# A decoder layer on one core: cross-attention's two layer norms move from VectorE to ScalarE

## The chip, the cores and the metric

The kernel runs on one core of one Trainium2 chip, in one launch. The metric is the device time of that launch in microseconds (us). Before the change it is 2805.99 us in the median of three runs (2805.66 to 2807.43).

## The reference

A post-norm decoder layer on x of 4 x 512 rows of 1024 columns, in float32:

- x = layernorm(x + self-attention(x)), with latent attention of 32 heads;
- x = layernorm(x + cross-attention(x, context)), with a context of 64 rows of 256 columns per batch, 32 query heads and 8 key heads of 32 columns, and an additive mask;
- x = layernorm(x + feed-forward(x)), with dynamic quantisation.

The change touches the first two layer norms, which the kernel computes in its cross-attention stage. For each row, layernorm(v) = (v - mean(v)) / sqrt(var(v) + 1e-5), without weights.

## The kernel before

The program has three parts, each behind a barrier of all engines: self-attention (two halves of two batches, up to about 2166 us), cross-attention (to about 2523 us) and feed-forward. Only the second changes.

Cross-attention works on 16 tiles of 128 rows. Each engine has its own instruction stream, written out by hand as a function `step` that is called for steps 0 to 21 or so (the helper `iterations`, line 824: eight steps written out, eight in a hardware loop of two rounds of four, some more behind it). In step t each engine works on several tiles at once, at a lag: `live(ts, lag)` (line 835) says that tile t - lag exists. Engines meet by semaphores, and within an engine the order of the text is the order of execution. In the order in which a tile n goes through:

- SyncE loads the mask rows and the tile of x + self-attention, `yin` (lines 847 and 850; the second waits until the first norm of the tile before the last is done, `a_x1`).
- VectorE makes the statistics of the first norm in step n (`stats`, line 1012: two BATCH_NORM_STATS2, an aggregate, and a one-column addition of 1e-5 at line 1021). GpSimd makes `rstd1`, a power of -0.5 on one column (line 1129).
- In step n + 1 VectorE makes `x1`, the first normalised tile, with one TENSOR_SCALAR (line 1058: subtract the mean, multiply by `rstd1`), between its second and third split of probabilities. It waits for `rstd1` and until the residual addition of tile n - 4 has read that slot of `x1`. PE turns `x1` (line 917), ScalarE copies the turned tile rounded (line 979), VectorE makes the rest (line 1005, `lo`), PE makes the scores (line 894), ScalarE copies them to `lg` (line 958).
- In step n + 2 GpSimd adds the mask (line 1117), VectorE takes the maximum (line 1073). In step n + 3 GpSimd subtracts the maximum (line 1122) and ScalarE takes the exponential (line 990).
- In step n + 4 PE turns the probabilities (line 872), ScalarE copies them rounded (line 971), VectorE makes the rest, PE multiplies with the values (line 879), ScalarE copies the result `avT` (line 954), PE turns it (line 886), VectorE scales it (`outputs`, lines 1027 and 1030), and GpSimd adds it to `x1` in two halves, `x2r` (line 1135).
- In step n + 5 VectorE makes the statistics of the second norm, in step n + 6 GpSimd `rstd2` (line 1126), behind that step's mask addition and subtraction, and VectorE `x2o`, the second normalised tile (line 1084). SyncE stores it in step n + 7 (line 853).

GpSimd's order within a step is: mask addition, subtraction of the maximum, `rstd2`, `rstd1`, the two residual additions. ScalarE's is: four copies of turned probabilities, two of the turned `x1`, two value copies, two score copies, the exponential, two value copies, two score copies. In every fourth step from step 4 on, the value block of the next batch is rounded on ScalarE (line 975) and split on VectorE (line 1005 with tile `vb`), and at the end of steps 4, 8 and 12 the key block is rounded on ScalarE (line 998) and split on VectorE (line 1041).

Of the kernel before, what the change touches and what calls it, by code (L numbers as in the profile page):

```python
# [10 lines left out]
F32 = mybir.dt.float32  # L11
# [93 lines left out]
def decoder_program(nc, x, xT, wdn, wqp, wqr, wvp, rope_tab, ident_in, cmask_in, ctx_in, ctxT, mask4, wg_in, wu_in, wd_in,  # L105
# [23 lines left out]
    with ctx:  # L129
# [670 lines left out]
        mv1, mv2 = sb("mv1", [P, 2], F32), sb("mv2", [P, 2], F32)  # L800
        ve1, ve2 = sb("ve1", [P, 1], F32), sb("ve2", [P, 1], F32)
        rstd1, rstd2 = sb("rstd1", [P, 1], F32), sb("rstd2", [P, 1], F32)

        bc_g, bc_u = sb("bc_g", [P, DM], F32), sb("bc_u", [P, DM], F32)
        bc_i, bc_sg, bc_su = (sb(n, [P, FF], F32) for n in ("bc_i", "bc_sg", "bc_su"))
# [29 lines left out]
        def live(t, lag):  # L835

            return 0 <= t - lag < NB

        with nc.Block() as block:
# [110 lines left out]
            @block.scalar  # L950
            def _(act):
                def values_out(n, q):
                    act.wait_ge(xv_done, n * 4 + q + 1)
                    nc.scalar.copy(avT[:, q % 2, :], ps[:VCOL, BV + q % 2, :]).then_inc(xv_out, 1)

                def scores_out(n, s, q):
                    act.wait_ge(xs_done, n * 4 + q + 1)
                    nc.scalar.activation(
                        lg[:, s, SEQ * q:SEQ * q + SEQ].rearrange("p (r k t) -> p k r t", r=REP, k=2),
                        ps[:, BS + q % 2, :].rearrange("p (k r t) -> p k r t", r=REP, k=2), ACT.Copy,  # L960
                        scale=1.0 / XD ** 0.5).then_inc(xs_out, 1)

                def step(r, s, ts):
                    t = 4 * r + s
                    n1, n4 = t - 1, t - 4
                    if ts == 4:
                        act.wait_ge(s_store, 16 * (Y_STORES * HALVES + 1))
                    if live(ts, 4):
                        for q in range(4):
                            act.wait_ge(xpT_done, n4 * 4 + q + 1)  # L970
                            nc.scalar.copy(xpT[0][:, 4 * q:4 * q + 4, :], ps[:, BT + q % 2, :].rearrange(
                                "p (k s) -> p k s", k=4)).then_inc(xpT_hi, 1)
                    if live(ts, 4) and s == 0:

                        nc.scalar.copy(vb[:, 0], vb_raw[:, r - 1]).then_inc(xvb_hi, 1)
                    if live(ts, 1):
                        for q in range(2):
                            act.wait_ge(x1T_done, n1 * 2 + q + 1)
                            nc.scalar.copy(x1T[0][:, 4 * q:4 * q + 4, :], ps[:, BS + q, :].rearrange(
                                "p (k s) -> p k s", k=4)).then_inc(x1T_hi, 1)  # L980
                    for half in range(2):
                        if live(ts, 4):
                            values_out(n4, 2 * half)
                            values_out(n4, 2 * half + 1)
                        if live(ts, 1):
                            scores_out(n1, (s + 3) % 4, 2 * half)
                            scores_out(n1, (s + 3) % 4, 2 * half + 1)
                        if half == 0 and live(ts, 3):
                            act.wait_ge(xsub, t - 2)
                            nc.scalar.activation(lg[:, (s + 1) % 4, :], lg[:, (s + 1) % 4, :], ACT.Exp).then_inc(xexp, 1)  # L990
                    if live(ts, 0) and s == 0:

                        if ts == 0:
                            act.wait_ge(kv_raw, 16 * BATCHES * (REP + 2))
                            act.wait_ge(kb_zero, 2)
                        for h in range(REP):
                            rows = slice(XD * h, XD * h + XD)
                            last = nc.scalar.copy(kb[0][rows, :, CTX * h:CTX * h + CTX], kc_raw[rows, r])
                        last.then_inc(xk_hi, 1)
                iterations(act, step, 4, 2)  # L1000

            @block.vector
            def _(dve):
# [5 lines left out]
                    sl = slice(4 * q, 4 * q + 4)  # L1009
                    lo(xpT[1][:, sl, :], ps[:, BT + q % 2, :].rearrange("p (k s) -> p k s", k=4), xpT[0][:, sl, :], xpT_lo)  # L1010

                def stats(src, st, mv, ve, s_stat, s_mean, s_var, n):

                    for k in range(2):
                        last = nc.vector.bn_stats(st[:, k, :], src[:, SEQ * k:SEQ * k + SEQ])
                    last.then_inc(s_stat, 1)
                    dve.wait_ge(s_stat, n + 1)
                    nc.vector.tensor_scalar(carry[:], halfneg[:], 1.0, None, ALU.mult)
                    nc.vector.bn_aggr(mv[:], st[:].rearrange("p a b -> p (a b)")).then_inc(s_mean, 1)
                    dve.wait_ge(s_mean, n + 1)  # L1020
                    nc.vector.tensor_scalar(ve[:], mv[:, 1:2], EPS, None, ALU.add).then_inc(s_var, 1)

                def outputs(n, q):
# [21 lines left out]
                def step(r, s, ts):  # L1045
# [5 lines left out]
                    if live(ts, 4):  # L1051
                        probs_lo(n4, 0)
                        probs_lo(n4, 1)
                    if live(ts, 1):
                        dve.wait_ge(a_rstd, t)
                        if ts >= 5:
                            dve.wait_ge(xres, t * 2 - 8)
                        nc.vector.tensor_scalar(x1[:, (s + 3) % 4, :], yin[:, (s + 1) % 2, :], mv1[:, 0:1], rstd1[:],
                                                ALU.subtract, ALU.mult).then_inc(a_x1, 1)
                    if live(ts, 4):  # L1060
                        probs_lo(n4, 2)
                        probs_lo(n4, 3)
# [12 lines left out]
                    if live(ts, 0):  # L1075
                        dve.wait_ge(y_ld[s % 2], (t - s % 2) * 8 + 16)
                        if ts >= 1:
                            dve.wait_ge(a_x1, t)
                        stats(yin[:, s % 2, :], st1, mv1, ve1, a_stat, a_mean, a_var, t)
                    if live(ts, 6):  # L1080
                        dve.wait_ge(d_rstd, t - 5)
                        if ts >= 8:
                            dve.wait_ge(x2_st[s % 2], (t - 6 - s % 2) * 8)
                        nc.vector.tensor_scalar(x2o[:, s % 2, :], x2r[:, s % 2, :], mv2[:, 0:1], rstd2[:],
                                                ALU.subtract, ALU.mult).then_inc(d_x2, 1)
                    if live(ts, 4):
                        if ts > 4:
                            dve.wait_ge(xres, n4 * 2)
# [2 lines left out]
                    if live(ts, 5):  # L1091
                        dve.wait_ge(xres, t * 2 - 8)
                        if ts >= 6:
                            dve.wait_ge(d_x2, t - 5)
                        stats(x2r[:, (s + 1) % 2, :], st2, mv2, ve2, d_stat, d_mean, d_var, t - 5)
                    if live(ts, 4):
                        outputs(n4, 2)
                        outputs(n4, 3)
# [5 lines left out]
            def _(pool):  # L1104
# [6 lines left out]
                def step(r, s, ts):  # L1111
                    t = 4 * r + s
                    if live(ts, 2):
                        l3 = lg[:, (s + 2) % 4, :].rearrange("p (h t) -> p h t", t=CTX)
                        pool.wait_ge(xs_out, t * 4 - 4)
                        pool.wait_ge(mk_ld[(s + 2) % 4], (t - 2 - (s + 2) % 4) * 4 + 16)
                        nc.gpsimd.tensor_tensor(l3, l3, mk[:, (s + 2) % 4, :].unsqueeze(1).broadcast_to([P, XHEADS, CTX]),
                                                ALU.add).then_inc(xmask, 1)
                    if live(ts, 3):
                        l3 = lg[:, (s + 1) % 4, :].rearrange("p (h t) -> p h t", t=CTX)  # L1120
                        pool.wait_ge(xmax, t - 2)
                        nc.gpsimd.tensor_tensor(l3, l3, mx[:, (s + 1) % 2, :].unsqueeze(2).broadcast_to([P, XHEADS, CTX]),
                                                ALU.subtract).then_inc(xsub, 1)
                    if live(ts, 6):
                        pool.wait_ge(d_var, t - 5)
                        nc.gpsimd.tensor_tensor(rstd2[:], ve2[:], halfneg[:], ALU.pow).then_inc(d_rstd, 1)
                    if live(ts, 0):
                        pool.wait_ge(a_var, t + 1)
                        nc.gpsimd.tensor_tensor(rstd1[:], ve1[:], halfneg[:], ALU.pow).then_inc(a_rstd, 1)
                    if live(ts, 4):  # L1130
                        for k in range(2):
                            if k == 0 and ts >= 6:
                                pool.wait_ge(d_x2, t - 5)
                            pool.wait_ge(xav_out, (t - 4) * 4 + 2 * k + 2)
                            nc.gpsimd.tensor_tensor(x2r[:, s % 2, SEQ * k:SEQ * k + SEQ], x1[:, s, SEQ * k:SEQ * k + SEQ],
                                                    av[:, SEQ * k:SEQ * k + SEQ], ALU.add).then_inc(xres, 1)
# [312 lines left out]
```

## Time and profile before

| what | us |
|---|---|
| median of three runs (lowest, highest) | 2805.99 (2805.66, 2807.43) |
| span of the profiled execution | 2804.6 |
| PE busy in the span | 2528.3 (90%) |
| VectorE (DVE) busy | 1869.6 (67%) |
| ScalarE (ACT) busy | 1483.1 (53%) |
| GpSimd (POOL) busy | 572.2 (20%) |

Of the profiled execution the span is given, from its first to its last recorded instruction, and no other time. Busy time is an average over three stages with different limits, so the stage that the change touches has to be read by itself. PE is the matrix engine (TensorE), PEld its weight loads; DVE is VectorE, ACT is ScalarE, POOL is GpSimd, SP is SyncE.

### The profile page before, as it was taken

The page shows a single profiled execution, that of the slowest core. Times are in us where ns is not written, and L with a number is a line of the kernel's source. Part 1 is how long each engine was busy: PE and PEld are TensorE (multiplying, and loading weights), DVE is VectorE, ACT ScalarE, POOL GpSimd, SP SyncE. Part 2 cuts the span into 40 slices and gives each one's busy share as a digit, 9 for nine tenths or more (in the row PEclk, how much of TensorE's full clock was granted, in tenths as well). Part 3 has the DMA queues.
Part 4 walks back from the last instruction along what each step waited for, and adds up shares of the span by engine and source line. Part 5 has one row for each costly group of instructions (what it writes and reads, how often), then busy time and mean ns, then how long its engine had stood idle before and what let it go on. Part 6 is the DMA issues. An engine that isn't in the chain of part 4 may idle for free. (4 is left out here: it accounts for less than half of the span.)

```text
span 2804.6 us, 41064 instructions
## 1 busy us (share of the span) xinstructions
PE 2528.3 (90%) x13296; PEld 2145.9 (77%) x13296; DVE 1869.6 (67%) x3506; ACT 1483.1 (53%) x3221; POOL 572.2 (20%) x356
## 2 busy tenths in 40 slices
PE   8799999999999999879999999999998475656987
PEld 6688888888888887668888888888887454445775
DVE  3466666666666665346666666666665799977987
ACT  3565656655566554356565665655653354444221
POOL 0110000100101000010010110101100556556654
PEclk9899999999999999889999999999999677777999
DMA  4122211112212212421111111111112231112231
GB/s 194 43 75 100 79 68 68 68 68 74 83 68 77 102 62 91 168 70 45 50 56 53 61 44 44 50 65 62 44 41 107 92 111 47 46 53 90 98 105 75
DMA packets 92140, 210.12 MB, mean 75 GB/s; under 512 B 16177, under 2 KB 36913, under 8 KB 89137
## 3 DMA queue, kind: packets, MB, share of 16 engines
q1 hardware_dynamic: 89872, 200.96, 20.1%
q10 hardware_dynamic: 2208, 8.39, 0.7%
q8 instruction: 34, 0.56, 0.1%
q14 instruction: 26, 0.21, 0.0%
HBM read 138.02 MB, written 71.30 MB: 75 GB/s over the span
## 5 line engine op out<-in xcount | busy, mean ns | idle before, releaser
L581 PE MATMUL ps<-wvo,outT 128*128 128x512 f32 x3072 | 737.9, 396 | 3.5 <-DVE outT L683 3.5
L581 PEld LDWEIGHTS ps<-wvo,outT 128*128 128x128 f32 x3072 | 570.0, 188 | 132.2 <-issue 15.4
L721 DVE TENSOR_TENSOR y<-ps,y 128x512 f32<-128x512 f32 x512 | 353.8, 691 | 252.0 <-PE ps L581 236.8
L631 ACT ACTIVATE prob<-ps,nmax 128x512 f32<-128x512 f32 (+3 forms) x512 | 267.7, 525 | 277.3 <-DVE nmax L712 273.5
L761 POOL TENSOR_TENSOR r_turn<-r_turn,sin 128x512 f32<-128x512 f32 x64 | 82.5, 1289 | 1200.6 <-ACT r_turn L623 1200.6
L522 PE MATMUL ps<-cq,wabs 128*128 128x512 f32 x1152 | 305.8, 411 | 11.5 <-DMA wabs<-keep_q 6.7
L652 ACT ACTIVATE prob<-prob,rinv 128x512 f32<-128x512 f32 (+3 forms) x512 | 246.1, 552 | 121.3 <-DVE rinv L734 121.3
L591 PEld LDWEIGHTS ps<-pT,kv 128*128 128x128 f32 x1536 | 246.0, 188 | 30.7 <-issue 7.8
L712 DVE TENSOR_REDUCE nmax<-ps 128x1 f32<-128x512 f32 (+3 forms) x512 | 251.5, 491 | 20.1
L591 PE MATMUL ps<-pT,kv 128*128 128x512 f32 (+3 forms) x1536 | 262.1, 320 | 0.0
L522 PEld LDWEIGHTS ps<-cq,wabs 128*128 128x128 f32 x1152 | 214.1, 195 | 52.9 <-DMA wabs<-keep_q 7.1
L683 DVE TENSOR_TENSOR pT<-ps,pT 128x512 fp32r<-128x512 f32 (+1 forms) x384 | 206.3, 592 | 14.2 <-ACT pT L610 14.2
L511 PE MATMUL ps<-ident,prob 128*128 128x128 f32 x1280 | 168.4, 280 | 21.6 <-ACT prob L652 21.6
L610 ACT CAST pT<-ps 128x512 fp32r<-128x512 f32 (+1 forms) x384 | 173.9, 533 | 2.9 <-PE ps L511 2.9
L683 DVE TENSOR_TENSOR outT<-ps,outT 128x512 fp32r<-128x512 f32 x128 | 88.5, 691 | 119.9 <-ACT outT L660 118.0
L545 PE MATMUL ps<-kvT,qlat 128*128 128x512 f32 (+3 forms) x512 | 165.4, 323 | 0.0
L547 PE MATMUL ps<-kr,q_rope 128*128 128x512 f32 (+3 forms) x512 | 165.2, 323 | 0.0
L546 PE MATMUL ps<-kvT,qlat 128*128 128x512 f32 (+3 forms) x512 | 164.7, 322 | 0.0
L544 PE MATMUL ps<-kvT,qlat 128*128 128x512 f32 (+3 forms) x512 | 158.3, 309 | 7.1 <-DVE q_rope L683 7.1
L548 PE MATMUL ps<-kr,q_rope 128*128 128x512 f32 (+3 forms) x512 | 164.2, 321 | 0.0
L612 ACT CAST qlat<-ps 128x512 fp32r<-128x512 f32 x128 | 75.2, 587 | 165.9 <-PE ps L522 165.9
L623 ACT COPY r_turn<-r_raw 32x512 f32<-32x512 f32 x256 | 158.1, 618 | 3.8
(155 smaller groups left out, 4452.7 us busy)
## 6 DMA issues: line engine op xcount, KB each, us to landing
keep_o<-wvo SPq DMA_DIRECT2D x64, 512.0 KB, 3.6
wvo<-keep_o SPq DMA_DIRECT2D x64, 512.0 KB, 4.3
wv_raw<-wvp SPq DMA_DIRECT2D x16, 1152.0 KB, 6.8
keep_q<-wabs SPq DMA_DIRECT2D x64, 192.0 KB, 1.9
wabs<-keep_q SPq DMA_DIRECT2D x64, 192.0 KB, 2.4
wq_raw<-wqp SPq DMA_DIRECT2D x16, 512.0 KB, 7.0
y<-x SPq DMA_DIRECT2D x2, 4096.0 KB, 23.0
yin<-y_dram SPq DMA_DIRECT2D x16, 512.0 KB, 3.4
```

Source lines behind the costliest of these rows:

```text
L511: last = nc.tensor.transpose(ps[:, TB0 + c // SEQ, c % SEQ:c % SEQ + P], prob[:, PCOL[i] + P * j:PCOL[i] + P * j + P], ident[:])
L522: last = nc.tensor.matmul(ps[:, PB0 + bank, :], wabs[wi][:, h, k, :], cq[xi][:, bq, k, :], start=(k == 0 and c == 0), stop=(k == KQ - 1 an ...
L545: nc.tensor.matmul(out, qlat[0][:, hm, rows], kvT[1][:, bm, keys], start=False, stop=False)
L547: nc.tensor.matmul(out, q_rope[:, hm, rows], kr[0][:, bm, keys], start=False, stop=False)
L581: last = nc.tensor.matmul(ps[:, PB0 + bank, :], outT[oi][:, bo, hh, P * i:P * i + P], wvo[wi][:, hh, SEQ * h:SEQ * h + SEQ], start=(hh == ...
L591: last = nc.tensor.matmul(ps[:, PB0 + bank, P * j:SEQ], kv[ki][:, b, j, :], pT[pi][:, TCOL[j]:TCOL[j] + TLEN[j]], start=(j == 0 and c == 0 ...
L610: nc.scalar.copy(pT[0][:, c:c + w], ps[:, TB0 + bank, 0:w]).then_inc(pT_hi, 1)
L631: nc.scalar.activation(prob[:, PCOL[i]:PCOL[i] + P * (i + 1)], ps[:, bk, c0:c0 + P * (i + 1)], ACT.Exp, bias=nmax[:, i:i + 1], accum_out=r ...
L652: nc.scalar.activation(prob[:, c:c + w], prob[:, c:c + w], ACT.Copy, scale=rinv[:, i:i + 1]).then_inc(norm_done, 1)
L683: nc.vector.tensor_tensor(dst, src, hi.bitcast(F32), ALU.subtract).then_inc(done, 1)
L712: nc.vector.tensor_reduce(nmax[:, i:i + 1], ps[:, bk, c0:c0 + w], AX, ALU.max, negate=True).then_inc(neg_max, 1)
L721: nc.vector.tensor_tensor(dst, ps[:, PB0 + bank, :], dst, ALU.add).then_inc(drained[bank], 1)
```

## The change

ScalarE computes both normalised tiles as one activation each, out = 1 * (scale * in + bias) with the function Identity, where scale is `rstd` and bias is -mean * `rstd`, one value per row. VectorE, which made them, now makes the negated mean `nm` in `stats` (a one-column product ahead of the addition of 1e-5). GpSimd makes the bias `shift`, a one-column product behind each root, for which it waits for its own root. The counters `a_rstd` and `d_rstd` rise by two for a tile. On ScalarE the first norm stands behind the four copies of turned probabilities, the second behind the copies of the turned `x1` and ahead of the value copies. ScalarE gets two more steps behind the loop. SyncE's stream is unchanged.

```diff
+        nm1, nm2 = sb("nm1", [P, 1], F32), sb("nm2", [P, 1], F32)
+        shift1, shift2 = sb("shift1", [P, 1], F32), sb("shift2", [P, 1], F32)
...
             @block.scalar
...
+                    if live(ts, 1):
+                        act.wait_ge(a_rstd, 2 * t)
+                        if ts >= 5:
+                            act.wait_ge(xres, t * 2 - 8)
+                        nc.scalar.activation(x1[:, (s + 3) % 4, :], yin[:, (s + 1) % 2, :], ACT.Identity,
+                                             bias=shift1[:], scale=rstd1[:]).then_inc(a_x1, 1)
                     if live(ts, 4) and s == 0:
 
                         nc.scalar.copy(vb[:, 0], vb_raw[:, r - 1]).then_inc(xvb_hi, 1)
...
+                    if live(ts, 6):
+                        act.wait_ge(d_rstd, 2 * t - 10)
+                        if ts >= 8:
+                            act.wait_ge(x2_st[s % 2], (t - 6 - s % 2) * 8)
+                        nc.scalar.activation(x2o[:, s % 2, :], x2r[:, s % 2, :], ACT.Identity,
+                                             bias=shift2[:], scale=rstd2[:]).then_inc(d_x2, 1)
                     for half in range(2):
                         if live(ts, 4):
                             values_out(n4, 2 * half)
...
-                iterations(act, step, 4, 2)
+                iterations(act, step, 6, 2)
...
-                def stats(src, st, mv, ve, s_stat, s_mean, s_var, n):
+                def stats(src, st, mv, nm, ve, s_stat, s_mean, s_var, n):
...
+                    nc.vector.tensor_scalar(nm[:], mv[:, 0:1], -1.0, None, ALU.mult)
                     nc.vector.tensor_scalar(ve[:], mv[:, 1:2], EPS, None, ALU.add).then_inc(s_var, 1)
...
-                    if live(ts, 1):
-                        dve.wait_ge(a_rstd, t)
-                        if ts >= 5:
-                            dve.wait_ge(xres, t * 2 - 8)
-                        nc.vector.tensor_scalar(x1[:, (s + 3) % 4, :], yin[:, (s + 1) % 2, :], mv1[:, 0:1], rstd1[:],
-                                                ALU.subtract, ALU.mult).then_inc(a_x1, 1)
...
-                    if live(ts, 6):
-                        dve.wait_ge(d_rstd, t - 5)
-                        if ts >= 8:
-                            dve.wait_ge(x2_st[s % 2], (t - 6 - s % 2) * 8)
-                        nc.vector.tensor_scalar(x2o[:, s % 2, :], x2r[:, s % 2, :], mv2[:, 0:1], rstd2[:],
-                                                ALU.subtract, ALU.mult).then_inc(d_x2, 1)
...
             @block.gpsimd
...
                         nc.gpsimd.tensor_tensor(rstd2[:], ve2[:], halfneg[:], ALU.pow).then_inc(d_rstd, 1)
+                        pool.wait_ge(d_rstd, 2 * t - 11)
+                        nc.gpsimd.tensor_tensor(shift2[:], rstd2[:], nm2[:], ALU.mult).then_inc(d_rstd, 1)
                     if live(ts, 0):
                         pool.wait_ge(a_var, t + 1)
                         nc.gpsimd.tensor_tensor(rstd1[:], ve1[:], halfneg[:], ALU.pow).then_inc(a_rstd, 1)
+                        pool.wait_ge(a_rstd, 2 * t + 1)
+                        nc.gpsimd.tensor_tensor(shift1[:], rstd1[:], nm1[:], ALU.mult).then_inc(a_rstd, 1)
```

## Rows read from the trace of the kernel before

**Rows 1.** Busy time by stretch: us, then per engine; PEclk, DMA share, GB/s.

```profile
core 0: us, PE busy (x) PEld busy (x) DVE busy (x) ACT busy (x) POOL busy (x), PEclk, DMA share, GB/s
2166.00:2523.50 357.50, 205.08 (x1216) 164.59 (x1216) 294.78 (x452) 163.90 (x260) 203.08 (x99) 0.73 0.21 74
2364.60:2368.50 3.90, 3.87 (x13) 2.91 (x14) 3.03 (x5) 1.76 (x3) 3.88 (x2) 0.50 0.40 137
2370.30:2373.90 3.60, 3.60 (x32) 3.05 (x31) 3.46 (x11) 3.51 (x6) 1.19 (x2) 1.00 0.09 38
```

**Rows 2.** Groups by line: count, busy us, mean ns, idle before and releaser.

```profile
L1058 DVE TENSOR_SCALAR x<-yin,mv,rstd 128x1024 f32<-128x1024 f32 x16 | 56.8, 3548 | 3.9 <-POOL rstd L1129 2.1 <-POOL x2r L1135 1.8
```

**Rows 3.** Timeline of an ordinary step: start us, us, engine, line, idle before.

```profile
2359.42 4.52 POOL L1117 TENSOR_TENSOR lg<-lg,mk 128x2048 f32<-128x2048 f32 x1
...
2359.51 4.98 DVE L1058 TENSOR_SCALAR x<-yin,mv,rstd 128x1024 f32<-128x1024 f32 x1 [0.21 <-POOL x2r L1135]
2363.88 4.09 POOL L1122 TENSOR_TENSOR lg<-lg,mx 128x2048 f32<-128x2048 f32 x1
...
2367.91 0.58 ACT L954 COPY avT<-ps 66x512 f32<-66x512 f32 x1 [0.69 <-PE ps L879]
2367.93 0.55 POOL L1126 TENSOR_TENSOR rstd<-ve,halfneg 128x1 f32<-128x1 f32 x1
...
2371.04 1.91 ACT L990 ACTIVATE lg<-lg 128x2048 f32<-128x2048 f32 x1
...
2372.85 1.05 ACT L954 COPY avT<-ps 66x512 f32<-66x512 f32 x2
...
2373.79 1.09 ACT L958 ACTIVATE lg<-ps 128x512 f32<-128x512 f32 x2
...
2376.61 1.27 POOL L1135 TENSOR_TENSOR x2r<-x,av 128x512 f32<-128x512 f32 x1 [1.55 <-DVE av L1030]
...
2377.84 4.52 POOL L1117 TENSOR_TENSOR lg<-lg,mk 128x2048 f32<-128x2048 f32 x1
```

**Rows 4.** Timeline of the run-in, steps 3 to 5.

```profile
2198.03 4.97 DVE L1058 TENSOR_SCALAR x<-yin,mv,rstd 128x1024 f32<-128x1024 f32 x1 [0.66 <-POOL rstd L1129]
...
2214.61 3.45 DVE L1058 TENSOR_SCALAR x<-yin,mv,rstd 128x1024 f32<-128x1024 f32 x1
...
2227.11 1.91 ACT L990 ACTIVATE lg<-lg 128x2048 f32<-128x2048 f32 x1
...
2232.66 4.51 POOL L1117 TENSOR_TENSOR lg<-lg,mk 128x2048 f32<-128x2048 f32 x1
```

**Rows 5.** Timeline of the step behind the key split, step 9.

```profile
2314.80 4.50 POOL L1117 TENSOR_TENSOR lg<-lg,mk 128x2048 f32<-128x2048 f32 x1
...
2315.64 9.62 DVE L1041 TENSOR_TENSOR kb<-kc_raw,kb 32x512 fp32r<-32x512 f32 x4 [2.14 <-ACT kb L998]
...
2327.80 1.91 PE L917 MATMUL ps<-ident,x 128*128 128x128 f32 x8
...
2328.05 0.58 ACT L971 CAST xpT<-ps 128x512 fp32r<-128x512 f32 x1 [0.27 <-PE ps L872]
...
2340.99 4.51 POOL L1117 TENSOR_TENSOR lg<-lg,mk 128x2048 f32<-128x2048 f32 x1
```

**Rows 6.** Timeline of a step with the value split, step 8.

```profile
2300.95 2.65 DVE L1005 TENSOR_TENSOR vb<-vb_raw,vb 128x264 fp32r<-128x264 f32 x1
```

**Rows 7.** Timeline of the run-out, steps 17 to 21.

```profile
2489.42 1.91 ACT L990 ACTIVATE lg<-lg 128x2048 f32<-128x2048 f32 x1 [5.27 <-POOL lg L1122]
...
2496.05 3.61 POOL L1122 TENSOR_TENSOR lg<-lg,mx 128x2048 f32<-128x2048 f32 x1
...
2519.62 0.81 DVE L1084 TENSOR_SCALAR x2o<-x2r,mv,rstd 128x1024 f32<-128x1024 f32 x1 [0.66 <-POOL rstd L1126]
```

**Rows 8.** Groups by line, shapes apart, over the whole span.

```profile
L652 ACT ACTIVATE prob<-prob,rinv 128x512 f32<-128x512 f32 x128 | 92.8, 725 | 121.3 <-DVE rinv L734 121.3
L765 POOL TENSOR_TENSOR r_sum<-r_sum,r_turn 128x512 f32<-128x512 f32 x64 | 82.8, 1294 | 10.1 <-POOL r_turn L761 9.2 <-DVE y L721 0.3
L1021 DVE TENSOR_SCALAR ve<-mv 128x1 f32<-128x1 f32 x32 | 4.9, 153 | 1.1
L295 ACT ACT_TABLE_LOAD x1 | 1.3, 1283 | 5.6 <-PEq L217 5.6
```

More of the change, by code:

```diff
@@ L1078, in step @@
                             dve.wait_ge(a_x1, t)
-                        stats(yin[:, s % 2, :], st1, mv1, ve1, a_stat, a_mean, a_var, t)
-                    if live(ts, 6):
-                        dve.wait_ge(d_rstd, t - 5)
-                        if ts >= 8:
-                            dve.wait_ge(x2_st[s % 2], (t - 6 - s % 2) * 8)
-                        nc.vector.tensor_scalar(x2o[:, s % 2, :], x2r[:, s % 2, :], mv2[:, 0:1], rstd2[:],
-                                                ALU.subtract, ALU.mult).then_inc(d_x2, 1)
+                        stats(yin[:, s % 2, :], st1, mv1, nm1, ve1, a_stat, a_mean, a_var, t)
                     if live(ts, 4):
@@ L1094, in step @@
                             dve.wait_ge(d_x2, t - 5)
-                        stats(x2r[:, (s + 1) % 2, :], st2, mv2, ve2, d_stat, d_mean, d_var, t - 5)
+                        stats(x2r[:, (s + 1) % 2, :], st2, mv2, nm2, ve2, d_stat, d_mean, d_var, t - 5)
                     if live(ts, 4):
```

## The prediction

> **What bounds the kernel now.** I read the busy time by stretch first, because the change touches one stage only: cross-attention with its two layer norms, 357.5 us of the 2804.6 us span. In it VectorE is busy 294.8 us (82%), PE 205, GpSimd 203, ScalarE 164, at a mean PE clock of 0.73 [rows 1]. VectorE is the engine to look at, and the groups by line say why: the first normalisation (line 1058) takes 3.55 us in the mean for 1024 columns [rows 2], while the second, with the same shape, takes 0.81 us [rows 7]. The timeline of one step shows the cause: line 1058 starts 0.09 us after GpSimd's mask addition and ends 0.55 us after it, at 4.98 us, so it was held by GpSimd [rows 3]. Ten of its 16 executions are held so, one for a part; five are short.
>
> I count steps from mask addition to mask addition, as that closes the loop: mask (step t), subtraction, square roots, residual addition (step t), mask (step t+1). An ordinary step takes 18.42 us [rows 3], and there are six near 18.4; the three that split the value block take 20.0 to 20.3; two of the three steps behind the key split take 26.19 [rows 5] and the first, without a second norm, 25.45 [rows 4] (steps whose end has no row: the same reading further along the timeline). ScalarE does not wait for GpSimd's square root: its value copies start at 2367.91, 0.02 us before the root does [rows 3].
>
> **The change, part by part.** VectorE loses both normalisations and gains two one-column products per step, each 0.15 us by the one-column addition beside it [rows 8]. In an ordinary step that is 4.98 + 0.81 - 0.3 = 5.5 us off VectorE, so VectorE, with under 13 of 18.4 us left, no longer bounds the step. The gain is what the next bound leaves of it.
>
> The next bound is new, and made by program order. ScalarE now executes the second normalisation ahead of the value copies, the score copies and the exponential of the same step, and waits there for a bias which GpSimd makes behind its mask addition and its subtraction. Behind ScalarE wait PE (turning the values), VectorE (outputs) and GpSimd's residual addition, which ends the step. That loop, from the mask's start:
> - Root's start: 2367.93 - 2359.42 = 8.51 us [rows 3]. The subtraction inside takes 4.09 us where the held VectorE operation gets in between, 3.61 us without one [rows 3, 7]. With the normalisation off VectorE I take 0.48 off: 8.03.
> - Root 0.55 [rows 3]. Then GpSimd waits for itself: 9.2 us over 64 times, 0.14 us [rows 8]. The one-column product has no row. Its ends: below, nothing; above, the root's 0.55, also one column. The two widths of GpSimd addition, 512 in 1.27 and 2048 in 4.52 [rows 3], extrapolate to 0.2 at one column, which I take: 8.92, and with 0.05 for the semaphore 8.97.
> - The activation of 1024 columns with scale and bias by row. Nearest rows: 512 columns with a scale by row 0.725 [rows 8], 2048 columns of exponential 1.91 [rows 3]; the line between gives 1.12, and 0.1 for the second operand makes 1.2 (ends 1.0 and 1.4). Neighbours on ScalarE overlap by 0.1, so the value copies start at 10.07, against 8.49 now (2367.91 - 2359.42).
> - Two value copies 0.94 (2373.79 - 2372.85) and two score copies 1.09 less the overlap [rows 3]: the exponential starts at 12.0. Nothing else is late there: PE had time to make scores and values.
> - From the exponential to the next mask, with VectorE not in the way: 2232.66 - 2227.11 = 5.55 [rows 4], a step of the run-in that has no second norm.
>
> Sum 17.56 us, against 18.42: a gain of 0.84, not 5.5. Bounds from the ends above: 17.2 to 18.1.
>
> In a value-split step VectorE's split of the value block reads SBUF twice and is held too: 2.65 us across the subtraction's end [rows 6]. In the changed kernel it comes while the mask addition runs, gets in after it, and costs the subtraction some 0.4: 17.95, against 20.1, so 2.15 less. If it is let in only after the subtraction, the step is about 1.5 longer.
>
> Behind the key split VectorE is held across mask and subtraction for 9.62 us [rows 5] before and after the change. The first normalisation then ran at once, ahead of PE's turn at 2327.80; now it stands on ScalarE behind the last probability copy (2328.05), ends at 2328.55 + 1.2, and PE turns some 2.05 us later [rows 5]. VectorE bounds the rest of that step and has lost 0.81 and gained 0.15. So +1.4 twice, and +2.2 in the first, which had no second norm to lose: +5.0 (ends +3 and +7).
>
> Run-in, up to the mask at 2232.66: two held operations go, 4.97 and 3.45 us [rows 4], each replaced by 1.2 + 0.34 on the same chain: -5.3. The first two norms were not held and get 0.7 longer each; the second also goes behind ScalarE's score copies; the value split there comes free some 1.6 earlier. I take -4 (ends -6 and -2).
>
> Run-out, past the mask of the last score tile: ScalarE was waiting for the subtraction and began the exponential at its end [rows 7]. Now root 0.55, wait 0.14, product 0.2, activation 1.1 and two value copies 0.94 stand between: +2.9 in each of two steps, less some 0.3 that other work hides in the second. The next gives +0.3. The last two norms, then alone on the chain, pay 0.34 + 0.39 each (1.2 for the 0.81 of [rows 7]): 1.6 with the rest. Together +7.5 (ends +5 and +9).
>
> At nothing: the loads of the norm's input and the stores of its output. SyncE waits for the same two counters, which now rise earlier in the step (the first norm by M + 3 instead of M + 5.1, M the mask's start), and no queue gets an instruction more. If they rose later, the loads would come late for the statistics, which have over 2 us to spare before ScalarE needs them; the stores would hold nothing up before the stage's end.
>
> Sum: 6 x 0.84 + 3 x 2.15 = 11.5 less in nine steps, 4 less in the run-in, 5.0 more behind the key splits, 7.5 more in the run-out: -3.0 us. The profiled span is 2804.6, and no time of that execution beyond the span is given; the median of the runs, 2805.99, lies 1.4 above it. I carry the difference over: 2803.0 us. A measurement here can tell about 0.2%, 5.6 us, from no change.
>
> Against the change speaks a rule of the Trainium skill (ScalarE: Activation LUTs, Rules for kernel authors): additions and multiplications belong on VectorE rather than ScalarE. By the two rows alone, 0.81 against an estimated 1.2 for 32 operations, it would cost 12.5 us if each were on the path. The trace agrees only where VectorE is not held: that is what the run-out and key-split terms are.
>
> **The rivals.** *PE at half clock in its second burst (slower).* PE's clock stood at 0.50 (1.2 GHz) for 3.9 us after its idle time and at 1.00 (2.4 GHz) from the turning of the values on [rows 1]: it rose in one unbroken stretch of products. In the changed kernel some 2 to 4 us of idling, in wait for ScalarE's second norm, lie between first and second half of that stretch. If the clock falls there, values and scores of the second half, 3.1 of the 3.60 us at full clock [rows 1], double; 0.5 of that hides beside the copies: +2.6 per step. One step in two gives 2815, all nine 2826. For it: the clock did fall between steps. Against: it fell there in a longer pause, that of the held normalisation (4.98) with the copies on either side. It decides from about four slow steps.
>
> *The wait does not bind (faster).* If value copies were not held by the second norm, the exponential would follow the subtraction's end, 8.1, and a step would take 8.1 + 5.55 = 13.7: nine steps save 6 x 4.7 + 3 x 6.4 = 47, in all 2767. Only program order speaks against it, but ScalarE executes in order.
>
> *Table loads (slower).* If the new function shared no table with the exponential, each step would switch twice; one switch lies on the loop. The row of a switch has 1.28 us [rows 8]: 15 steps, +19, 2822. The Trainium skill (ScalarE: Activation LUTs, Table sets: the hidden batching unit) has identity in every set, so no load; no run yet shows it.
>
> *The value split is let in only behind the subtraction:* 4 x 1.5 = +6, 2809.
>
> **How the numbers follow.** The forecast (2795 to 2810 of its own, from the ends of its terms) has 0.64: 0.23 faster by over 0.2%, 0.38 within, 0.03 slower, since -5.6 lies inside its ends. Half clock 0.22 (0.18 slower, 0.04 within); table loads 0.04, slower; value split 0.05 (0.04 within, 0.01 slower); no binding wait 0.05, faster. Together 0.28 faster, 0.46 within, 0.26 slower. The range goes from the forecast's lower end, 2795, to half clock in most steps, 2821; outside it lie the wait that does not bind and half clock in all.
>
> **What would show it.** Right: ordinary steps near 17.6 us; ScalarE idle before the second norm, ended by GpSimd's product, some 4 us a step; the subtraction at 3.6; VectorE waiting for PE before its outputs; the steps behind the key split over 27; the run-out 7 longer. Wrong: ordinary steps under 17 or over 18.5, value products at half clock behind the second norm, the product over 0.6 us, a table load between norm and exponential.

## The result, and the profile after the change

The changed kernel takes 2810.36 us in the median of 20 runs (2808.84 to 2813.47), against 2806.24 for the kernel before in 20 runs on the same chip (2804.98 to 2808.47): ratio 1.0015, 95% interval [1.0008, 1.0021]. It is slower by 4.1 us. That is inside the range given and within 0.2%, but on the other side of the forecast, 2803.0. The profiled execution took 2809.6 us, its span is 2807.8, 3.2 more than before.

By stretch the change did what it says. The view of busy time, for the cross-attention stage of the changed kernel:

```profile
core 0: us, PE busy (x) PEld busy (x) DVE busy (x) ACT busy (x) POOL busy (x), PEclk, DMA share, GB/s
2166.90:2526.70 359.80, 209.90 (x1216) 165.20 (x1216) 230.09 (x452) 197.69 (x293) 200.13 (x132) 0.78 0.20 73
```

VectorE lost 65 us of busy time in this stage (294.8 to 230.1) and ScalarE got 34 more (163.9 to 197.7), but the stage did not get shorter [rows 1]. The groups by line of the same stretch, shapes apart, say where the new work waits:

```profile
L979 ACT ACTIVATE x<-yin,shift,rstd 128x1024 f32<-128x1024 f32 x16 | 19.9, 1241 | 7.7 <-POOL shift L1136 7.6
L993 ACT ACTIVATE x2o<-x2r,shift,rstd 128x1024 f32<-128x1024 f32 x16 | 19.8, 1240 | 52.9 <-POOL shift L1131 52.9
...
L1131 POOL TENSOR_TENSOR shift<-rstd,nm 128x1 f32<-128x1 f32 x16 | 3.2, 198 | 1.3
L1136 POOL TENSOR_TENSOR shift<-rstd,nm 128x1 f32<-128x1 f32 x16 | 3.0, 190 | 1.3
```

An activation takes 1.24 us and a product on GpSimd 0.19 to 0.20. The first norm hardly waits (7.7 us in all), while the second waits 52.9 us for the product behind GpSimd's mask addition and subtraction. The timeline of step 7 (start us, us, engine, line, idle before) answers to [rows 3]:

```profile
2274.30 4.55 POOL L1120 TENSOR_TENSOR lg<-lg,mk 128x2048 f32<-128x2048 f32 x1
...
2278.80 3.63 POOL L1125 TENSOR_TENSOR lg<-lg,mx 128x2048 f32<-128x2048 f32 x1
...
2282.38 0.55 POOL L1129 TENSOR_TENSOR rstd<-ve,halfneg 128x1 f32<-128x1 f32 x1
...
2283.01 0.19 POOL L1131 TENSOR_TENSOR shift<-rstd,nm 128x1 f32<-128x1 f32 x1
2283.24 1.24 ACT L993 ACTIVATE x2o<-x2r,shift,rstd 128x1024 f32<-128x1024 f32 x1 [3.54 <-POOL shift L1131]
...
2284.39 1.04 ACT L956 COPY avT<-ps 66x512 f32<-66x512 f32 x2
...
2285.09 0.92 PE L888 MATMUL ps<-ident,avT 66*128 66x66 f32 x8 [2.75 <-ACT avT L956]
...
2285.82 1.98 PE L881 MATMUL ps<-xpT,vb 128*66 128x512 f32 x6
...
2286.30 1.92 ACT L1004 ACTIVATE lg<-lg 128x2048 f32<-128x2048 f32 x1
...
2287.60 2.76 PE L896 MATMUL ps<-kb,x1T 128*128 128x256 f32 x12
...
2293.20 4.54 POOL L1120 TENSOR_TENSOR lg<-lg,mk 128x2048 f32<-128x2048 f32 x1
```

Down to the exponential, 12.0 us behind the mask's start, this is the loop of the prediction. What follows is not: scores in 2.76 us, and 18.90 us to the next mask instead of 17.56. The step ahead of it, step 6, has the same lines and the same pause of PE in front of them, but products at full speed; its end is the first line above, 17.54 us behind its own mask:

```profile
2256.76 4.54 POOL L1120 TENSOR_TENSOR lg<-lg,mk 128x2048 f32<-128x2048 f32 x1
...
2267.54 0.92 PE L888 MATMUL ps<-ident,avT 66*128 66x66 f32 x8 [2.75 <-ACT avT L956]
...
2268.27 1.60 PE L881 MATMUL ps<-xpT,vb 128*66 128x512 f32 x6
...
2269.70 1.53 PE L896 MATMUL ps<-kb,x1T 128*128 128x256 f32 x12
```

The busy time of PE by stretch in step 7 (stretch, us, PE busy, PEclk, DMA share, GB/s) shows why: the clock fell to 0.50 (1.2 GHz) 1.8 us after PE had begun again behind its pause.

```profile
core 0: us, PE busy (x), PEclk, DMA share, GB/s
2282.30:2285.10 2.80, 0.05 (x2) 1.00 0.00 0
2285.10:2286.90 1.80, 1.75 (x13) 0.97 0.76 297
2286.90:2290.10 3.20, 3.20 (x15) 0.50 0.04 7
```

Read step by step from mask to mask, with the stage from GpSimd's first instruction in it to its first in the next (2166.77 to 2523.52 before, 2167.07 to 2526.66 after), the change of 2.84 us is made up so:

| part of the stage | before, us | after, us | change | forecast |
|---|---|---|---|---|
| run-in, to the mask of step 5 | 65.89 | 61.92 | -4.0 | -4 |
| three steps behind a key split | 77.83 | 83.56 | +5.7 | +5.0 |
| six ordinary steps | 110.38 | 110.55 | +0.2 | -5.0 |
| three value-split steps | 60.33 | 53.39 | -6.9 | -6.5 |
| run-out | 42.32 | 50.17 | +7.9 | +7.5 |

Of the six ordinary steps two took 17.54 and 17.55 us, and four 18.64 to 19.01.

### The profile page after: what moved, and what is told of

It is laid out like the page before. It is cut to its first block and busy times, and to the rows that moved or that the text cites. A ratio compares the mean times of both kernels' runs of the same rounds, so it can differ in the third digit from the quotient of the medians.

```text
span 2807.8 us, 41166 instructions
## 1 busy us (share of the span) xinstructions
PE 2534.0 (90%) x13296; PEld 2146.2 (76%) x13296; DVE 1806.6 (64%) x3506; ACT 1516.9 (54%) x3253; POOL 568.7 (20%) x388
```

## The experiments

Nine kernels, timed on three chips, each against the kernel before on its own chip; the medians of before were 2806.68, 2806.2 and 2807.38 us. Where an interval is given, it is that of the ratio to the kernel before. A difference from the changed kernel is one between medians that need not come from the same chip; the kernels before lie within 1.2 us of each other. Step times and timelines are those of one profiled execution of each kernel.

**Is it the second norm's place, and which norm pays?** Three variants of the changed kernel.

Second norm behind the exponential on ScalarE, instead of ahead of the value copies:

```diff
-                    if live(ts, 6):
-                        act.wait_ge(d_rstd, 2 * t - 10)
...
                             nc.scalar.activation(lg[:, (s + 1) % 4, :], lg[:, (s + 1) % 4, :], ACT.Exp).then_inc(xexp, 1)
+                        if half == 0 and live(ts, 6):
+                            act.wait_ge(d_rstd, 2 * t - 10)
...
```

> The changed kernel with the second norm's activation moved behind the exponential in ScalarE's order; the computation is the same. Theory (ScalarE's wait for GpSimd's bias closes the step's loop): the exponential follows the subtraction's end, some 8.1 us after the mask's start, and the norm adds 1.15 behind it, so a step comes to 15 to 16 us instead of 17.6 to 19.0; the run-out gives back 3 to 4 us; in all 20 to 30 us under the changed kernel, about 2783. Rival (the PE clock or VectorE bounds the step whatever ScalarE waits for): within 4 us of the changed kernel, 2806 to 2812.

Measured 2792.69 us (2791.51 to 2793.89), ratio 0.995 [0.9937, 0.9964]: 17.7 under the changed kernel. In the timeline of step 6 of this kernel the exponential no longer waits for the second norm:

```profile
2266.72 1.91 ACT L998 ACTIVATE lg<-lg 128x2048 f32<-128x2048 f32 x1
...
2268.52 1.23 ACT L1003 ACTIVATE x2o<-x2r,shift,rstd 128x1024 f32<-128x1024 f32 x1
```

It starts 8.5 us behind the mask's start (2258.22) instead of 12.0, and the ordinary steps take 15.65 to 16.95, 13.4 less over six. So the wait did bind, by program order alone. The run-out gives back 3.8, as expected. The gain in all is smaller than expected: the three value-split steps still take 17.3 to 17.5, those behind the key split 27.8, 28.6 and 28.5, and the norm now stands ahead of the second pair of value copies with its own 1.24 us.

First norm on ScalarE, second back on VectorE:

```diff
-                        nc.scalar.activation(x2o[:, s % 2, :], x2r[:, s % 2, :], ACT.Identity,
-                                             bias=shift2[:], scale=rstd2[:]).then_inc(d_x2, 1)
...
+                        nc.vector.tensor_scalar(x2o[:, s % 2, :], x2r[:, s % 2, :], mv2[:, 0:1], rstd2[:],
+                                                ALU.subtract, ALU.mult).then_inc(d_x2, 1)
```

> Half of the change: the first norm on ScalarE with its bias from GpSimd, the second on VectorE as before; the computation is the same. Theory: the held VectorE operation goes and no wait on ScalarE comes, so the step is the subtraction's end (8.1) plus 5.55, if VectorE's 13 to 14 us of work let it: 14 to 15 us a step, run-out as before, steps behind the key split 2 us longer; 30 to 40 us under the kernel before, 2766 to 2776. Rival (taking work off VectorE is worth little whatever else is done): within 6 us of the kernel before.

Measured 2780.88 us (2777.76 to 2782.45), ratio 0.9909 [0.9894, 0.9924]: faster than both kernels, though some 5 us over the upper end expected. The ordinary steps take 15.7 to 16.2 and not 14 to 15, which is some 0.7 to 1.2 over in each of six; the steps behind the key split, at 27.7 to 28.5, are about 2 longer than before, as expected.

Second norm on ScalarE, first back on VectorE:

```diff
-                        nc.scalar.activation(x1[:, (s + 3) % 4, :], yin[:, (s + 1) % 2, :], ACT.Identity,
-                                             bias=shift1[:], scale=rstd1[:]).then_inc(a_x1, 1)
...
+                        nc.vector.tensor_scalar(x1[:, (s + 3) % 4, :], yin[:, (s + 1) % 2, :], mv1[:, 0:1], rstd1[:],
+                                                ALU.subtract, ALU.mult).then_inc(a_x1, 1)
```

> The other half: the second norm on ScalarE with its bias from GpSimd, the first on VectorE as before, held by GpSimd; the computation is the same. Theory: all of the cost and none of the gain: ordinary steps 18.1 to 18.6, value-split steps near 20, run-out 7 to 8 us longer, so 5 to 10 us over the kernel before, 2811 to 2816. Rival (the second norm's move costs nothing, the loss lies in the first norm's): within 3 us of the kernel before.

Measured 2808.69 us (2806.32 to 2810.52), ratio 1.0007 [0.9998, 1.0016]: 2.0 over before, under the 2811 to 2816 expected and inside the time of the rival. Read by parts, the rival fails all the same. The groups by line of this kernel:

```profile
L1068 DVE TENSOR_SCALAR x<-yin,mv,rstd 128x1024 f32<-128x1024 f32 x16 | 55.9, 3493 | 3.0 <-POOL rstd L1135 2.1 <-POOL x2r L1141 0.7 <-issue 0.2
...
L987 ACT ACTIVATE x2o<-x2r,shift,rstd 128x1024 f32<-128x1024 f32 x16 | 19.9, 1243 | 31.6 <-POOL shift L1132 31.6
```

The held first norm is as long as before [rows 2]. Its run-out is 49.56 us, 7.2 over before, so nearly all of the changed kernel's +7.9 there is the second norm's. What was not expected is a gain elsewhere that pays back more than half of it: 2.4 in six ordinary steps (17.95 to 18.05) and 1.6 in the steps behind a key split (25.4 to 25.5); why was not followed up.

Taken together: the first norm alone gives -25.8 us, the second alone +2.0, both +4.1. On top of the first the second costs 29.5 us (2810.36 against 2780.88), some fifteen times what it costs alone; 5.9 of that are half clock, by the idle products below. While VectorE holds the step, most of ScalarE's wait hides beside it; with VectorE out of the way it is the bound.

**Is it PE's clock that makes four of six ordinary steps long?** Idle products between the first and the second half, whose result nothing reads; first 16 in each ordinary step, then also 8 in each value-split step.

```diff
                         scores(n1, 0)
                         scores(n1, 1)
+                    if live(ts, 6) and live(ts, 1) and s >= 2:
+                        for k in range(16):
+                            nc.tensor.matmul(ps[:, BO + 1, REP * VCOL:SEQ], x1T[0][:, 0, :], kb[0][:, 0, 0:SEQ - REP * VCOL],
+                                             start=True, stop=True)
```

> The changed kernel with 16 idle products on PE (into PSUM columns that nothing reads) behind the first half of the scores, in the ordinary steps alone (6, 7, 10, 11, 14 and 15); the computation is the same. Theory (four of the six ordinary steps take 18.6 to 19.0 us and not 17.55 because PE's clock falls while PE waits for ScalarE's second norm): the clock stays at 1.00 through the second half of the values and scores, all six come to 17.5 to 17.6, in all 4 to 6 us under the changed kernel. Rival (those steps are long for another reason, or the clock does not depend on the pause): no step changes, within 1.5 us of the changed kernel, or longer by the filler where it delays the turning of the values.

Measured 2808.83 us (2805.54 to 2811.29), ratio 1.0008 [0.9999, 1.0017]. All six ordinary steps took 17.53 to 17.64 us: there the clock was the cause. But the three value-split steps, 17.72 to 17.85 in the changed kernel, rose to between 19.05 and 19.16, since now the clock fell there, and the time fell by 1.5 only where 4 to 6 were expected. In step 8 the scores of the first half had run faster than in the changed kernel (2.08 us for 2.76), so PE came sooner to its wait and paused for 1.48 us in place of 0.79. PE by stretch in step 8 of this kernel:

```profile
core 0: us, PE busy (x), PEclk, DMA share, GB/s
...
2304.00:2305.00 1.00, 0.99 (x7) 0.74 1.07 422
2305.00:2306.00 1.00, 1.00 (x4) 0.50 0.43 123
```

With the products in the value-split steps too:

```diff
-                    if live(ts, 6) and live(ts, 1) and s >= 2:
-                        for k in range(16):
+                    if live(ts, 6) and live(ts, 1) and s != 1:
+                        for k in range(16 if s else 8):
```

> The changed kernel with idle TensorE products (their result is used by nothing) in the pause between the two halves, 16 in each ordinary step and 8 in each value-split step, where the filler of ordinary steps alone had left the clock falling. Theory (the clock falls behind the pause and that alone makes ordinary steps 18.6 to 19.0 instead of 17.55): all nine steps take 17.5 to 17.9, about 5 us less than the change in all, 2805. Rival (the filler only shifts where the clock falls): the value-split steps stay at 19.1 or another step rises by as much, and the time stays at 2809 to 2810.

Measured 2804.51 us (2801.63 to 2808.13), ratio 0.9997 [0.9988, 1.0006], 5.9 under the changed kernel: all nine steps take 17.54 to 17.82 in the profiled execution. That one, 2801.63, is the fastest of eleven; the steps of the longer ones are not on record. PE in step 7 of this kernel, where line 933 is the filler:

```profile
2282.73 1.98 PE L933 MATMUL ps<-kb,x1T 128*128 128x248 f32 x16
2284.55 0.66 PE L888 MATMUL ps<-ident,avT 66*128 66x66 f32 x8
2285.01 1.59 PE L881 MATMUL ps<-xpT,vb 128*66 128x512 f32 x6
2286.44 1.53 PE L896 MATMUL ps<-kb,x1T 128*128 128x256 f32 x12
```

Without PE's pause, values and scores take 1.59 and 1.53 us where they took 1.98 and 2.76. This is the forecast's own case, and near its time: 1.7 us under before where the forecast had 3.0, though the interval takes in no change.

**Are the steps behind the key split long because of the first norm's place?** The first norm moves from behind the fourth probability copy to behind the second.

```diff
                             nc.scalar.copy(xpT[0][:, 4 * q:4 * q + 4, :], ps[:, BT + q % 2, :].rearrange(
                                 "p (k s) -> p k s", k=4)).then_inc(xpT_hi, 1)
+                            if q == 1:
+                                first_norm(s, ts, t)
```

> The changed kernel with the first normalisation's activation placed behind the second probability copy in ScalarE's order instead of behind the fourth. Theory (in a key-split step the first normalisation now waits on ScalarE behind two copies that wait for TensorE's long run of key products): the three key-split steps lose about 2 us each, from 27.9 to about 25.9, so about 6 us less in all; in the ordinary steps the first normalisation ends earlier, TensorE's pause behind it is longer, and the clock may fall in more of them, 0 to 3 us back. Sum 2804 to 2807, against 2810 for the change. Rival (the key-split steps are set by TensorE's key products alone): they stay at 27.9 and the time at 2810.

Measured 2806.54 us (2805.15 to 2807.85), ratio 1.0001 [0.9992, 1.001]. The three steps fell from 27.8 and 27.9 to 25.6, 2.2 each, so the place was the cause. Yet the time fell by 3.8 only: the six ordinary steps rose by 5.7 in all and the three with a value split by 3.7. The timeline of step 6 of this kernel:

```profile
2258.53 1.24 ACT L999 ACTIVATE x2o<-x2r,shift,rstd 128x1024 f32<-128x1024 f32 x1 [4.97 <-POOL shift L1137]
...
2261.29 2.80 PE L881 MATMUL ps<-xpT,vb 128*66 128x512 f32 x6
...
2263.89 2.73 PE L896 MATMUL ps<-kb,x1T 128*128 128x256 f32 x12
```

ScalarE comes to the second norm earlier and waits longer for the same product (4.97 us, where step 6 of the changed kernel has 3.96), PE pauses for 4.36 us in place of 2.75, and the second half runs at half clock. Whether that is all of it, the same kernel with idle products shows:

```diff
+                    if live(ts, 6) and live(ts, 1) and s != 1:
+                        for k in range(24 if s else 14):
+                            nc.tensor.matmul(ps[:, BO + 1, REP * VCOL:SEQ], x1T[0][:, 0, :], kb[0][:, 0, 0:SEQ - REP * VCOL],
+                                             start=True, stop=True)
```

> The changed kernel with the first normalisation behind the second probability copy, and idle TensorE products (their result is used by nothing) in the pause between the two halves: 24 in each ordinary step, 14 in each value-split step. Theory (with the first normalisation earlier the key-split steps are 2.2 us shorter, and the other nine steps are long only because TensorE's longer pause lets its clock fall): key-split steps 25.6 as without the filler, the nine others 17.5 to 17.9 instead of 17.8 to 20.1; 2792 to 2797, against 2806.5 without the filler. Rival (the nine steps are long because the earlier first normalisation or a later second one is late in itself): they stay near 19 on the mean and the time at 2805 to 2807.

Measured 2794.69 us (2792.72 to 2797.06), ratio 0.9955 [0.9942, 0.9969]: 11.9 less by work that computes nothing (on another chip, whose kernel before was 1.2 slower). Eight of the nine steps take 17.6 to 18.2; in one (18.95) the clock still fell partway through the values, and the scores ran at half clock.

One gain had not been expected: step 4 of the run-in fell from 19.13 to 14.04 us with the early first norm, without idle products. In the changed kernel the value split came 0.04 us behind the start of GpSimd's subtraction and was held to its end; TensorE's first values wait for it. The timeline of the changed kernel:

```profile
2214.35 3.64 POOL L1125 TENSOR_TENSOR lg<-lg,mx 128x2048 f32<-128x2048 f32 x1
2214.39 3.89 DVE L1019 TENSOR_TENSOR vb<-vb_raw,vb 128x264 fp32r<-128x264 f32 x1 [0.75 <-ACT vb L983]
...
2218.33 2.67 PE L881 MATMUL ps<-xpT,vb 128*66 128x512 f32 x6 [3.13 <-DVE vb L1019]
```

With the first norm earlier, the split came ahead of the subtraction and was held by the mask addition alone, whose end (2214.51) it passes by 0.30:

```profile
2213.67 1.14 DVE L1025 TENSOR_TENSOR vb<-vb_raw,vb 128x264 fp32r<-128x264 f32 x1
...
2214.45 3.85 POOL L1131 TENSOR_TENSOR lg<-lg,mx 128x2048 f32<-128x2048 f32 x1
```

The first values start 4.93 us behind the mask there, against 8.47: 3.5 of the 5.1 us. The other 1.6 are the clock: in the changed kernel PE had idled 3.13 us for the split, and the first half's values and scores took 2.67 and 2.08 us at half clock, against 1.62 and 1.55.

**Is VectorE's long normalisation held by GpSimd?** That was read from start and end times alone. The kernel before, with GpSimd's mask addition and subtraction of the maximum done on 2 of 32 heads; the rest of both is left out.

```diff
-                        l3 = lg[:, (s + 2) % 4, :].rearrange("p (h t) -> p h t", t=CTX)
+                        l3 = lg[:, (s + 2) % 4, :].rearrange("p (h t) -> p h t", t=CTX)[:, 0:2, :]
...
-                        l3 = lg[:, (s + 1) % 4, :].rearrange("p (h t) -> p h t", t=CTX)
+                        l3 = lg[:, (s + 1) % 4, :].rearrange("p (h t) -> p h t", t=CTX)[:, 0:2, :]
```

> The kernel before, with GpSimd's mask addition and max subtraction done on 2 of the 32 heads only; the rest of the two operations is left out, so this run shows durations and no usable layer. Theory (VectorE's second normalisation, 4.9 us beside GpSimd's passes and 0.81 us without them, is held up by them): all 16 executions take about 0.8 us, and an ordinary step about 14.2 us instead of 18.4. Rival (it is long for another reason, such as its two per-row operands): it stays near 4.9 us.

(This text calls the long normalisation the second one; it is the first, line 1058, that takes 4.9 us beside GpSimd's passes.) One run, 2722.7 us; its groups by line, from 2100 to 2460 us:

```profile
L1058 DVE TENSOR_SCALAR x<-yin,mv,rstd 128x1024 f32<-128x1024 f32 x16 | 13.9, 866 | 3.9 <-POOL rstd L1129 2.1 <-POOL x2r L1135 1.9
...
L1041 DVE TENSOR_TENSOR kb<-kc_raw,kb 32x512 fp32r<-32x512 f32 x16 | 12.3, 766 | 10.9 <-ACT kb L998 10.7
```

All 16 take 0.87 us in the mean, against 3.55 [rows 2]; a key split of four pieces, 9.62 us in [rows 5], comes to 3.1, and a value split, 2.65 in [rows 6], to 0.42. Ordinary steps take 14.0 to 14.4. So GpSimd's two passes make the operation long, and not its two operands by row. The Trainium skill (SBUF — State Buffer, Who interferes with whom) has VectorE and GpSimd share a pair of ports as an exclusive lock, for which a VectorE instruction with two inputs from SBUF contends with a GpSimd instruction that reads SBUF. The two timelines of the value split agree: 0.04 us behind the subtraction's start it ends 0.29 behind the subtraction's end, and 0.78 ahead of it 0.30 behind the mask addition's end.

**The version that beats both.** First norm on ScalarE behind the second probability copy, second norm on VectorE: the diffs of the second variant and of the early first norm together.

> Only the first normalisation on ScalarE, the second as before on VectorE, and the first behind the second probability copy instead of the fourth. Theory (from the second split on these steps are VectorE's chain, and it starts when the first normalised tile is there): key-split steps from 28.4 to about 26.4, ordinary ones from 15.75 to about 14.5; 2766 to 2775. Rival (the copies of the first half already end when TensorE is ready for the next product, so an earlier tile is only waited for elsewhere): 2781, as with the first alone in its place.

Measured 2762.67 us (2761.2 to 2763.68), ratio 0.9842 [0.9829, 0.9856], 47.7 under the changed kernel. The timeline of step 10 of this kernel:

```profile
2324.24 4.56 POOL L1127 TENSOR_TENSOR lg<-lg,mk 128x2048 f32<-128x2048 f32 x1
2324.31 1.24 ACT L970 ACTIVATE x<-yin,shift,rstd 128x1024 f32<-128x1024 f32 x1 [2.14 <-POOL x2r L1147]
...
2332.42 1.92 ACT L1004 ACTIVATE lg<-lg 128x2048 f32<-128x2048 f32 x1 [0.34 <-POOL lg L1132]
...
2333.02 0.81 DVE L1094 TENSOR_SCALAR x2o<-x2r,mv,rstd 128x1024 f32<-128x1024 f32 x1
...
2339.14 4.56 POOL L1127 TENSOR_TENSOR lg<-lg,mk 128x2048 f32<-128x2048 f32 x1
```

The first norm runs beside the mask addition without being held, the exponential follows the subtraction's end, and the second norm is short on VectorE, since GpSimd's passes are over. Ordinary steps take 14.8 to 14.9 us, near the 14.2 without the passes. The time is 3 us under the lower end expected, mainly because step 4 of the run-in (13.97) gained as above.

## Why the prediction failed, step by step

**The wait of the new loop: right.** The forecast put ordinary steps at 17.56 us by the chain subtraction, root, product, second norm, value copies, score copies, exponential. Two of the six took 17.54 and 17.55, and with PE kept busy all six took 17.54 to 17.64. The terms: activation 1.24 (1.2 taken), product 0.19 to 0.20 (0.2), subtraction 3.63 in ordinary steps (3.61), exponential 12.0 behind the mask (12.0). That the wait binds, the variant with the second norm behind the exponential shows. By the Trainium skill (ScalarE: Activation LUTs, What ACT_TABLE_LOAD costs) an activation with a bias by row takes some 0.28 us and 0.833 ns for each element in a row, and 0.09 more for a scale by row: an estimate of 1.23 at 1024, and the trace has 1.24.

**The step that failed: "6 x 0.84", the ordinary steps at full clock.** They lost 0.2 us in place of gaining 5.0. That alone turns the sum from -3.0 to +2.2; the other terms, within 0.7 each, add the 0.6 to the 2.8 measured. The rival at half clock came true in four steps of six: values and scores of the second half took 4.2 to 4.7 us in them instead of 3.1. It had a chance of 0.22, and was priced at 2.6 us a step; it cost 1.1 to 1.5, because the clock rose again ahead of the end in some steps, and fell only partway through the values in others. The argument against it, that the clock had been seen to fall only in a longer pause, misread the trace of before. That trace has no pause of 2 to 4 us at this place, but it has one in step 4 of the run-in, where PE waits for the held first norm:

```profile
2218.11 1.36 PE L917 MATMUL ps<-ident,x 128*128 128x128 f32 x8 [2.71 <-DVE x L1058]
```

The busy time of PE behind that pause, by stretch:

```profile
core 0: us, PE busy (x), PEclk, DMA share, GB/s
2218.10:2218.80 0.70, 0.69 (x6) 0.99 0.00 0
2218.80:2219.50 0.70, 0.68 (x4) 0.50 0.59 117
```

The clock fell there 0.7 us after PE had begun again behind 2.71 us of idling, within the 2 to 4 us that the prediction foresaw. So the half-clock case should have had more than 0.22. The two kernels with idle products show the cause.

**Steps behind the key split: right mechanism, +5.7 for +5.0.** The timeline of step 9 of the changed kernel:

```profile
2324.89 1.24 ACT L979 ACTIVATE x<-yin,shift,rstd 128x1024 f32<-128x1024 f32 x1
...
2326.27 1.97 PE L919 MATMUL ps<-ident,x 128*128 128x128 f32 x8 [2.02 <-ACT x L979]
```

PE turns the tile 15.2 us behind the mask's start (2311.05), where it did so 13.0 behind it [rows 5]; the forecast had 2.05 later, it is 2.2. The kernel with the first norm earlier takes 2.2 off each.

**Value-split steps: right, -6.9 for -6.5.** The split is let in between mask addition and subtraction, as forecast, and costs less there: the subtraction takes 3.81 in these steps, 0.19 over 3.62, where 0.4 had been taken.

**Run-out: right, +7.9 for +7.5.** Its first step, in the timeline of the changed kernel:

```profile
2485.46 1.24 ACT L993 ACTIVATE x2o<-x2r,shift,rstd 128x1024 f32<-128x1024 f32 x1 [7.35 <-POOL shift L1131]
...
2487.54 1.92 ACT L1004 ACTIVATE lg<-lg 128x2048 f32<-128x2048 f32 x1
```

The subtraction ended at 2484.65 (2481.04 + 3.61), so the exponential follows it by 2.9 us, where before it started at its end [rows 7]; 2.9 was the forecast.

**Run-in: the sum is right, the reason only in part.** -4.0 as forecast, but step 4 holds a cost that was not in it: the value split kept out until the subtraction's end, one of the rivals, priced at 1.5 and seen in this step alone. The split was to come free some 1.6 us earlier; it came free 0.4 earlier (8.42 behind the mask, 8.86 before). The early first norm takes 5.1 us off that step, 3.5 by the split and 1.6 by the clock. So without that cost the term would have been near -9: the held operations that went were worth more than the forecast counted, and two errors made a right sum.

**The other rivals.** No table load: among ScalarE's groups of the stage there is none. That the wait would not bind is refuted.

**What stays open.** Pauses of 2.71 and 2.75 us kept the clock in two ordinary steps, 2.75, 2.96, 2.72 and 2.02 lost it in the other four, and with the filler in ordinary steps alone one of 1.48 lost it in a value-split step. In the kernel with the early first norm and idle products, 1.93 kept it in step 6 and 1.94 lost it in step 7. The length of the pause by itself does not tell them apart, and what does is not shown. Of the 4.1 us between the medians 2.8 lie in this stage of the profiled executions and 0.3 ahead of it; the rest was not followed up.

## What to carry to other kernels

Before moving an operation to an engine that executes in order, ask what is queued behind it there and when its operands come: the first norm's were ready early and its move was worth 25.8 us alone and 43.5 in a better place, while the second's came late in the step and cost 29.5 on top. A change of two symmetric parts is two changes, and each has to be costed with the other in place. Where a new wait puts a pause into TensorE's burst, count the half-clock case as likely, not as a remainder.

## What the runs showed of the hardware that was not expected

- TensorE's clock fell behind pauses as short as 1.48 us, and stayed at full behind one of 2.75: of two steps with pauses of 1.93 and 1.94 us one kept it and one lost it. Idle products in the pause saved 5.9 us in the changed kernel and 11.9 with the first norm earlier, net of their own time.
- A VectorE operation with two inputs from SBUF that starts 0.04 us behind GpSimd's subtraction takes 3.89 us, 1.14 when it starts 0.78 ahead of it, and 0.42 without GpSimd's long passes: the order of two starts is worth 5.1 us of a step, 1.6 of them by TensorE's clock.
